# Grouped mixes, batch 0's maxima in the stack rows, and a reordered first step and tail in a gated cross-attention block

**Profile.** One profiled execution on the slowest core, in us unless ns is written; L12 is line 12 of the kernel. 1 busy time (PEld: TensorE's weight loads), 2 busy tenths in 40 slices (PEclk: granted clock), 3 DMA queues, 4 the chain that ended last, 5 costly groups with the idle time before them and its releaser, 6 DMA issues.

```text
span 228.5 us, 4989 instructions
## 1 busy us (share of the span) xinstructions
PE 188.7 (83%) x1841; PEld 115.7 (51%) x1849; DVE 161.3 (71%) x488; ACT 137.4 (60%) x240; POOL 73.3 (32%) x87
## 2 busy tenths in 40 slices
PE   8899885898997989888999999899979987761404
PEld 8555454345653456446656665665545564441202
DVE  2763571574989468987996889599789968249481
ACT  2336652451484298749777977887795588582340
POOL 6051647033149201860173128015511301301210
PEclk9999996758999599999999999999999999795575
DMA  5656999840114320451145225204500000000000
GB/s 171 215 146 176 295 232 354 202 130 19 52 55 125 87 66 3 134 134 41 45 133 136 83 56 150 63 21 128 137 20 3 4 6 17 0 10 8 0 18 18
DMA packets 19267, 21.11 MB, mean 92 GB/s; under 512 B 2388, under 2 KB 17172, under 8 KB 18988
## 3 DMA queue, kind: packets, MB, share of 16 engines
q1 hardware_dynamic: 18786, 20.60, 32.4%
q10 hardware_dynamic: 458, 0.20, 0.3%
HBM read 7.84 MB, written 0.82 MB: 38 GB/s over the span
## 4 chain that ended last, share of the span: by engine, by line
PE 53%; DVE 22%; issue 9%; DMA 5%; SPq 4%; ACT 4%; POOL 1%; POOLq 0%; DVEq 0%; ACTq 0%
PE ps_m L1288 8%; PE ps_o L1415 8%; PE ps_m L1312 8%; PE ps_s L1336 6%; PE ps_t L1393 6%; DVE mx L908 6%; DVE hb L1040 3%; PE ps_m L1300 3%; PE ps_m L1476 3%; PE ps_m L1440 2%; DMA w_sb<-wT 2%; DMA stk_q<-parts 2%; SPq L417 2%; PE ps_m L1459 2%; DVE yo L1048 1%
## 5 line engine op out<-in xcount | busy, mean ns | idle before, releaser
L683 ACT ACTIVATE pr<-ps_t 128x400 f32<-128x400 f32 (+1 forms) x96 | 47.5, 502 | 36.0 <-PE ps_t L1393 35.6
L908 DVE TENSOR_REDUCE mx<-ps_s 100x1 f32<-100x361 f32 x112 | 54.3, 525 | 4.4 <-PE ps_s L1336 3.1
L1415 PE MATMUL ps_o<-pr,va 128*32 128x100 f32 (+1 forms) x768 | 36.8, 270 | 3.0 <-ACT pr L683 2.9
L1336 PE MATMUL ps_s<-stk_k,stk_q 96*128 96x361 bf16 x112 | 33.0, 343 | 6.0 <-DVE mx L908 3.0
L1393 PE MATMUL ps_t<-stk_q,stk_k 98*128 98x100 bf16 (+1 forms) x384 | 33.4, 214 | 0.0
L1415 PEld LDWEIGHTS ps_o<-pr,va 128*32 128x32 f32 (+1 forms) x768 | 15.7, 111 | 28.9 <-issue 22.8
L1393 PEld LDWEIGHTS ps_t<-stk_q,stk_k 98*128 98x128 bf16 (+1 forms) x384 | 22.1, 100 | 13.4 <-issue 7.6
L1288 PE MATMUL ps_m<-ctx_sb,w_sb 128*128 128x361 f32 x64 | 24.9, 518 | 0.3 <-DMA ctx_sb<-ctxT 0.3
L1312 PE MATMUL ps_m<-w_sb,ctx_sb 128*128 128x256 f32 (+1 forms) x88 | 25.1, 413 | 0.0
L554 POOL TENSOR_TENSOR xb<-x,b2g 100x256 f32<-100x256 f32 x8 | 5.8, 728 | 55.3 <-DVE mvf L998 55.3
L633 ACT ACTIVATE kqf<-ps_m,col_sb 128x361 f32<-128x361 f32 x16 | 9.0, 564 | 18.0 <-PE ps_m L1288 18.0
(11 more groups left out here) (189 smaller groups left out, 324.9 us busy)
## 6 DMA issues: line engine op xcount, KB each, us to landing
stk_k<-parts SPq DMA_DIRECT2D x42, 180.5 KB, 2.8
stk_q<-parts SPq DMA_DIRECT2D x46, 64.0 KB, 2.4
ctx_sb<-ctxT SPq DMA_DIRECT2D x8, 361.0 KB, 3.7
stk_k<-parts SPq DMA_DIRECT2D x12, 90.2 KB, 2.2
w_sb<-wT SPq DMA_DIRECT2D x4, 256.0 KB, 5.1
w_sb<-w1T SPq DMA_DIRECT2D x1, 1024.0 KB, 9.7
w_sb<-w2T SPq DMA_DIRECT2D x1, 1024.0 KB, 7.2
out<-yo SPq DMA_DIRECT2D x8, 100.0 KB
```

What stands on the lines that cost most here:

```text
L683: nc.scalar.activation(pr[0:KEYS[c], u % 3, :], ps_t[0:KEYS[c], u % 2, 0:G * LQ], ACT.Exp, scale=SCALE).then_inc(exp_done, 1)
L908: V.reduce_max(mx[:, s:s + 1], ps_s[0:LQ, s % 3, 0:LK], AX_X).then_inc(s_read, 1)
L1336: MM(ps_s[:, s % 3, 0:LK], stk_q[0:TR, b % RING, s, :], stk_k[0:TR, b % RING, s, :], start=True, stop=True).then_inc(s_full, 1)
L1415: last = MM(ps_o[32 * j:32 * j + 32, g * LQ:(g + 1) * LQ], va[0:KEYS[c], b % 2, c, s, :], pr[0:KEYS[c], u % 3, j * LQ:(j + 1) * LQ], start ...
```

**Starting point.**

- median of 3 runs: 238.75 us (231.78 to 240.81)
- profiled execution, its time: 231.83 us
- its span in the profile: 228.5 us
- PE (TensorE) busy: 188.7 us, 83%
- DVE (VectorE) busy: 161.3 us, 71%
- ACT (ScalarE) busy: 137.4 us, 60%
- POOL (GpSimd) busy: 73.3 us, 32%
- granted TensorE clock, mean: 0.907 of full speed

**Reference program.**

```python
# x (8, 100, 256), ctx (8, 361, 256)
q, k, v = LN(x) @ wq.T + bq, ctx @ wk.T + bk, ctx @ wv.T + bv
attn = softmax(q k^T / 4)                      # 16 heads of 16
x = x + tanh(g_xattn) * ((attn v) @ wd.T + bd)
h = gelu(bitlinear(LN(x), w1, b1))             # 256 -> 1024
x = x + tanh(g_ffn) * bitlinear(h, w2, b2)     # 1024 -> 256
# bitlinear(x, w, b) = act_quant(rmsnorm(x)) @ weight_quant(w).T + b
```

**Modification.** The mixes of batches 1 to 6 are issued in groups of four units, and their `scores_k` and `exps` in pairs, with six buffers `pr` instead of three; the feed-forward products of these steps sit at later units. Batch 0's negated maxima are transposed into partitions 96 and 97 and copied into the stack rows, and its product with the row of ones is gone. Batch 1's keys and queries are split separately, with the queries' first part on GpSimd, and loads of weights, `tanh` and the sums of the weights move later. In the last step and tail, batch 7's first feed-forward part goes ahead of batch 6's factor, its rounding is on VectorE, batch 5's last product has a bank of its own, the last half is split 3 to 5, and TensorE has 18 products (`fill`) of 512 columns that nothing reads.

```diff
@@ -36,6 +36,8 @@
 NC = len(KEYS)
 G = 4
 UNITS = (NH // G) * NC
+MIXES = 4
+EXPS = 6
 QP = P
...
         nm = sb("nm", [LQ, MR, NH], BF16)
         nmT = sb("nmT", [MR * NH, LQ], BF16)
-        nm0 = sb("nm0", [LQ, NH, MR], BF16)
-        nm0T = sb("nm0T", [MR, NH // G, G * LQ], BF16)
+        nm0 = sb("nm0", [LQ, NH, TR + MR], BF16)
         va = sb("va", [P, 2, NC, NH, 32])
...
@@ -279,13 +282,13 @@

         K_AT, XT_AT, Q_AT = 1, 2, 3
         P0_AT, STEPS_AT, P1_AT = 4, 6, 8
-        V0_AT, V1_AT, Q1T_AT, H0_AT, H1_AT, Q2T_AT = 5, 6, 6, 7, 8, 9
+        V0_AT, V1_AT, Q1T_AT, H0_AT, H1_AT, Q2T_AT = 5, 6, 8, 9, 10, 11
         LATER = 2

         HEADS_BY = [0, 0, 1, 2, 3, 5, 6, 7, 9, 11, 13, 16, 16]

...
                 self.names = [name for name, there in [
-                    ("Vb", n == 0), ("m1", n == 0), ("m0", n == -1), ("K0", n <= 0), ("xT", n == -2), ("Q", n == -2),
-                    ("K1", kqv), ("xT", kqv and n != -2), ("m2", n == 0), ("Q", kqv and n != -2),
-                    ("V01", maxs and attn), ("m3", n == 0), ("ws1", n == 1),
+                    ("Vb", n == 0), ("m1", n == 0), ("m0", n == -1), ("V01", n == 0), ("K0", n <= 0), ("xT", n == 0), ("xT", n == -2),
+                    ("Q", n == -2), ("m2", n == 0), ("K1", kqv), ("xT", kqv and n not in (-2, 0)),
+                    ("Q", kqv and n != -2),
+                    ("V01", maxs and n > 0), ("m3", n == 0), ("ws1", n == 1),
                     ("q1T", up), ("h0", up), ("h1", up), ("q2T", down), ("Kn", self.ahead), ("ws0", n == 0), ("V2", maxs and attn),
-                    ("rawT", attn), ("y", down), ("cnT", attn), ("dense", attn)] if there]
+                    ("rawT", attn), ("y", down and n < NB - 1), ("cnT", attn), ("dense", attn)] if there]
                 self.v_heads = 0 if n == 0 else HEADS_BY[V1_AT + 1]

...
         TAIL = Step(NB, at)
         TAIL.names = ["y6", "y7"]
-        FH, HCH = F // 2, FCH // 2
+        FH = F // 2
+        SPLIT = [(0, 3), (3, FCH)]
+        FILL = (8, 4, 6)

...
             def stack(b, part):

-                sp.wait_ge((p0_done, p1_done, p2_done)[part], b + 1)
+                if b == 1:
+                    sp.wait_ge((key_part, key_part1, key_part2)[part], 3)
+                else:
+                    sp.wait_ge((p0_done, p1_done, p2_done)[part], b + 1)
                 if part == 0 and b >= RING:
                     sp.wait_ge(t_full, UNITS * (b - RING + 1))
                 for t in rows_of(part, 0):
                     sp.dma_start(stk_k[t:TR:NT, b % RING].rearrange("d h k -> d (h k)"), parts[:, part, 0:CH * LK]
                                  ).then_inc(stacked[b % RING], 16)
+                if b == 1:
+                    sp.wait_ge((p0_done, p1_done, p2_done)[part], b + 1)
                 for t in rows_of(part, 1):
                     sp.dma_start(stk_q[t:TR:NT, b % RING].rearrange("d h k -> d (h k)"), parts[:, part, CH * LK:CH * KQ]
                                  ).then_inc(stacked[b % RING], 16)
...
                     stack(b + 2, 2)
                 if b == -1:
+                    sp.dma_start(row_sb[:, D:R1], rows[D:R1].partition_broadcast(P)).then_inc(s_row, 16)
+                    sp.dma_start(w1_sb[:, :, :], w1T).then_inc(s_w1, 16)
                     sp.dma_start(w_sb[:, 3], wT[:, 3]).then_inc(s_wd, 16)
-                    sp.dma_start(w2_sb[:, :, :], w2T).then_inc(s_w2, 16)
-                    sp.dma_start(row_sb[:, R1:R1 + F], rows[R1:R1 + F].partition_broadcast(P)).then_inc(s_b1, 16)
                 if st.maxs and b >= 0:
                     maxima(b + 1, st)
+                if b == 0:
+                    sp.dma_start(row_sb[:, R1:R1 + F], rows[R1:R1 + F].partition_broadcast(P)).then_inc(s_b1, 16)
+                    sp.dma_start(w2_sb[:, :, :], w2T).then_inc(s_w2, 16)
...
+            def second_split(st):
+
+                q = slice(CH * LK, CH * KQ)
+                k = slice(0, CH * LK)
+                gp.wait_ge(key_part2, 2)
+                gp.wait_ge(key_part, 3)
+                nc.gpsimd.tensor_tensor(res[:, k], kqf[:, 1, k], parts[:, 0, k], ALU.subtract).then_inc(key_res, 1)
+                gp.wait_ge(first_stacked, FIRST_STACKS)
+                gp.wait_ge(free[st.bank("Q")], st.before("Q") + 1)
+                nc.gpsimd.tensor_copy(parts[:, 0, q], kqf[:, 1, q]).then_inc(p0_done, 1)
+                gp.wait_ge(p0_done, 2)
+                nc.gpsimd.tensor_tensor(res[:, q], kqf[:, 1, q], parts[:, 0, q], ALU.subtract).then_inc(r1_done, 1)
+                gp.wait_ge(key_part1, 3)
+                nc.gpsimd.tensor_tensor(parts[:, 2, k], res[:, k], parts[:, 1, k], ALU.subtract).then_inc(key_part2, 1)
+                gp.wait_ge(p1_done, 2)
+                nc.gpsimd.tensor_tensor(parts[:, 2, q], res[:, q], parts[:, 1, q], ALU.subtract).then_inc(p2_done, 1)

...
@@ -571,12 +599,8 @@
                     first_split(st)
                     return
                 if b == -1:
-                    gp.wait_ge(k0_part2, 2)
-                    residue(1, 1)
-                    residue(1, 2)
+                    second_split(st)
                     x_roots()
-                    gate_biases()
...
                 gp.wait_ge(six_steps, 1)
                 nc.gpsimd.tensor_scalar(q2[:, :], hq[:, :], 1.0, -ROUND, ALU.mult, ALU.add).then_inc(six_q2, 1)

-                gp.wait_ge(factors, NB)
-                link(nc.gpsimd.tensor_scalar(xq[:, :], xc[:, :], fct[:, 1, 3:4], ROUND, ALU.mult, ALU.add))
-                nc.gpsimd.tensor_scalar(q1[:, :], xq[:, :], 1.0, -ROUND, ALU.mult, ALU.add).then_inc(q1_ready, 1)
                 gp.wait_ge(y_ready, NB - 2)
                 x1_bias(NB - 1)
                 gp.wait_ge(last_steps[0], 1)
                 gp.wait_ge(six_turned, 1)
-                nc.gpsimd.tensor_scalar(q2[:, 0:FH], hq[:, 0:FH], 1.0, -ROUND, ALU.mult, ALU.add
-                                        ).then_inc(last_q2[0], 1)
+                at_ = slice(SPLIT[0][0] * P, SPLIT[0][1] * P)
+                nc.gpsimd.tensor_scalar(q2[:, at_], hq[:, at_], 1.0, -ROUND, ALU.mult, ALU.add).then_inc(last_q2[0], 1)

             for st in STEPS:
                 step(st)
...
+            def second_keys_part0(st):
+
+                k = slice(0, CH * LK)
+                act.wait_ge(free[st.bank("K0")], st.before("K0") + 1)
+                act.wait_ge(free[st.bank("K1")], st.before("K1") + 1)
+                act.wait_ge(first_stacked, FIRST_STACKS)
+                act.wait_ge(late_part0, LATE_PART0)
+                nc.scalar.activation(parts[:, 0, k], kqf[:, 1, k], ACT.Copy).then_inc(key_part, 1)
+
+            def second_keys_part1():
+
+                k = slice(0, CH * LK)
+                act.wait_ge(key_res, 3)
+                wait_stacks(act, 0)
+                nc.scalar.activation(parts[:, 1, k], res[:, k], ACT.Copy).then_inc(key_part1, 1)
+
+            def second_queries_part1():
+
+                q = slice(CH * LK, CH * KQ)
+                act.wait_ge(r1_done, 2)
+                nc.scalar.activation(parts[:, 1, q], res[:, q], ACT.Copy).then_inc(p1_done, 1)

             def exps(b, u):
                 c = u % NC

                 act.wait_ge(t_full, UNITS * b + u + 1)
                 act.wait_ge(pv_done, UNITS * b + u + 1)
-                nc.scalar.activation(pr[0:KEYS[c], u % 3, :], ps_t[0:KEYS[c], u % 2, 0:G * LQ], ACT.Exp,
+                nc.scalar.activation(pr[0:KEYS[c], u % EXPS, :], ps_t[0:KEYS[c], u % 2, 0:G * LQ], ACT.Exp,
                                      scale=SCALE).then_inc(exp_done, 1)

...
             def first_maxima(g, st):

                 ps = given(act, st, f"m{g}").bitcast(BF16)
-                nc.scalar.activation(nm0T[:, g, :], ps[0:MR, 0:G * LQ], ACT.Copy).then_inc(free[st.bank(f"m{g}")], 1)
+                first = FIRST[g * G]
+                nc.scalar.activation(stk_q[TR:TR + MR, 0, first:first + 2 * G - 1:2, 0:LQ],
+                                     ps[TR:TR + MR, 0:G * LQ].rearrange("r (h q) -> r h q", q=LQ), ACT.Copy
+                                     ).then_inc(free[st.bank(f"m{g}")], 1)

...
                 for u in range(UNITS):
                     if b == 0 and u % NC == 0 and u > 0:
                         first_maxima(u // NC, st)
-                    if st.attn:
+                    if st.grouped and st.kqv and u == XT_AT:
+                        xT_evict(b + 2, st)
+                    if st.grouped and u == Q1T_AT:
+                        q1T_evict(st)
+                    if st.grouped and u % 2 == 0:
+                        exps(b, u)
+                        exps(b, u + 1)
+                    elif st.attn and not st.grouped:
...
                         part1(b + 2)
-                    if st.down and u == st.place(STEPS_AT):
+                    if st.down and u == (STEPS_AT if st.grouped else STEPS_AT + LATER):
                         to_steps(b - 2)
-                    if st.up and u == st.place(Q1T_AT):
```

(238 more changed lines are left out.)

138 lines of the change are left out of this document (66 added, 72 removed).

**Outcome.** The kernel after takes 216.27 us (median of 4 runs, 216.12 to 216.71), against 235.3 us before (median of 4, 231.78 to 240.81). The profiled execution takes 216.32 us, its span is 214.5 us, 14.0 less than before, and the mean granted clock is 0.964 instead of 0.907.

A forecast was written before the change was run, and what follows sets the result against it. TensorE was taken to bound steps 1 to 6, with VectorE close behind. Savings of 11, 3.5 and 4 us sum to 18.5, giving 213 us from 231.8 or 220 from the median; 218 was chosen between, range 209 to 229.

The forecast's parts named there:

- largest term: Steps 1 to 6: grouping the mixes takes each step to 19 us, 1.8 less, 11 us in all.
- grouping the mixes in steps 1 to 6: Steps 1 to 6: about 11 separate groups become three, 4.4 us of TensorE a step; 1.8 come through, 11 us in all.
- the start: Step 0: twelve ones-row products go (3 to 5 us), stacks' wait may shorten; part eaten by later work, 3.5 us saved.
- the tail: Tail: batch 7 first, without a factor chain and GpSimd hop ahead; filling may hold the clock up; 4 us saved.
- a sixth of the grouping's 11: Step 1: one of the six grouped steps, each forecast to save 1.8 us.
- The failed step: Steps 1 to 6: a mix behind another saves 0.21 + 0.36, about 0.55 us; 8 x 0.55 = 4.4 us of TensorE.
- the next limit: Steps 1 to 6: VectorE works 17.3 us a step and cannot be packed fully, so a step takes 19 us.
- The rival named for a slower kernel: Steps 1 to 6: groups wait 1.3 us for their last exponential, 23 us, giving about 243 us; slower had chance 0.02.
- The two pieces of the forecast: Step 0: twelve ones-row products go, 3 to 5 us; the wait for batch 1's stacks may shorten a microsecond or two.
- the filling products: Tail: they may hold the clock up, as part of the 4 us saved there.

**Why the prediction was right in its total and wrong in its largest term.**

The prediction said 218 us in 209 to 229, and the kernel took 216.3. It got there by a sum of 18.5 us: 11 from grouping the mixes in steps 1 to 6, 3.5 from the start, 4 from the tail. The profiled span fell by 14.0 us, and the parts were others. The total came out close by luck: the largest term had the wrong sign, and the start and step 1, for which it had 3.5 us and a sixth of the grouping's 11, gave 13.9.

**The main cause.** The gain is the start and step 1, not the grouping. To the end of step 0 the kernel went from 53.73 to 44.57 us, in step 1 from 26.25 to 21.53, in the tail from 27.37 to 24.37, while steps 2 to 6 went up from 103.92 to 106.73. With the mixes of steps 1 to 6 back in their old order and places and all else changed, the kernel ran at 0.925 of the time before (0.915 to 0.935), the whole change at 0.933 (0.931 to 0.936). The kernel before with the grouping and its late places alone ran at 1.016 (1.007 to 1.025), but most of that is not the grouping: in its trace the grouped steps 1 to 6 took 131.01 us instead of 130.17, and the start, ahead of them, 58.04 instead of 53.73, since batch 1's stacks landed 3.4 us later there.

**Grouping (forecast -11 us, measured +0.8 to +2.0 in steps 1 to 6).** Alone it took these steps from 130.17 to 131.01 us, and on top of the rest of the change from 126.21 to 128.26. The failed step is this one: a mix behind another saves 0.55 us, a step has 8 such places, so 4.4 us of TensorE, of which 1.8 come through. Two things were wrong in it.

- 0.36 us of the 0.55 was idle time of the *weight load* of the mix. TensorE's products ran on meanwhile: in steps 3 and 4 before, the idle time ahead of the mix's products was 0.0. Products were busy 20.00 us in a step of 20.85 before and 19.16 and 18.91 after, so about 1 us of busy time was saved, not 4.4. A switch does cost something: 8 mix products took 0.38 us alone and 32 in a row 0.90, not four times 0.38. The Trainium skill, in TensorEngine Tiling (Array Packing), Key Properties, says that changing the tiling mode drains the engine; these rows fit that.
- What was saved did not come through, because VectorE's program stood right behind TensorE as a limit. With the feed-forward products at their early units, steps 3 and 4 took 41.39 us grouped and 41.70 ungrouped. When each maximum was cut from 525 to 338 ns, by taking it over half of the keys, they took 39.18 grouped and 40.99 ungrouped. The forecast had named VectorE as the next limit and still allowed 1.8 us a step; it allowed 0.15.

Most of the loss came from the later places that went with the grouping. They put the second half of the hidden layer behind all 16 maxima on VectorE; the next keys waited for its bank (2.3 us in two steps), and the last four mixes stood behind those keys. This cost 2.5 us in steps 3 and 4 (43.87 against 41.39 with the early places). Step 6 lost 1.8 us (21.29 against 19.48): TensorE waited 1.97 us for a maximum there, and its clock was 0.50 for about 3 us behind it. With the grouping alone the same step had the same wait, kept its clock at 1.00 and took 19.70. Step 5 gained 0.9 us (19.16 against 20.05). The rival named for a slower kernel, that groups wait for their last exponential, did not come: no idle time ahead of a mix's products after is put down to ScalarE.

**The start (forecast -3.5 us, measured -9.2).** The two pieces of the forecast were there: twelve products with the row of ones are gone, and the wait for batch 1's stacks shrank from 2.35 to 1.13 us. The size fell short by 5.7 us. The forecast took the clock as given and had nothing for the work that was moved ahead of the wait. Before, from the landing of the stacks to the end of step 0, TensorE's granted clock was 0.62 of full speed (at the half level, 1.2 of 2.4 GHz, in long parts), and that stretch took 16.78 us. After, the clock stayed at 1.00, and the stretch took 9.51 us with less work in it; the same four products for the next keys took 2.53 us there before and 1.39 after. A mean of 0.62 means about 12.8 us at the half level, so the clock can have cost 6.4 us at most (an estimate, by which work at half the clock takes at most twice as long).

Two pieces are shown by single traces. Six traces with the changed start end step 0 at 43.34 to 45.49 us. With the twelve products with the row of ones put back, it ended at 48.50. With batch 1's values put back behind the wait it ended at 47.03, where the wait was 2.53 us and the clock 0.84 from 36 to 46 us. A clock held at 1.00 is not needed for the gain: four of the six had 0.81 to 0.84 in this stretch. The rest goes with the earlier issue of the stacks by the separate split of keys and queries (last issue at 29.63 us instead of 31.53), which was not tried by itself. Whether filling the wait alone would have held the clock stays open, since in the traced run of the kernel before with 14 more products in that wait the stacks landed 2.3 us later, and a wait of 2.44 us came behind the filling.

The clock fell behind waits, but the length of one wait does not decide: after the wait of 1.13 us it stayed at 1.00, while with the row of ones put back it fell to 0.50 although no wait ahead of that was longer than 0.86 us. The Trainium skill, in TensorE: Matmul & The Clock Gate, part 1, says that the clock gate opens and closes by how busy the engine has been recently; these rows fit that, and do not show more.

**Step 1 (in the forecast only as a sixth of the grouping, measured -4.7 us).** Ungrouped, with the rest of the change, step 1 took 22.30 us; with the grouping alone it took 26.08. So most of this, too, is not the grouping. It is in large part the clock, 0.88 in this step before and 1.00 after: with the product with the row of ones put back and all else of the change in place, the step had a clock of 0.85 and took 24.57 us, 3.0 more than the 21.53 after. Before, VectorE stood in one operation on a single column, TensorE was busy for only 0.74 us from 70 to 72 us, and the clock was 0.50 from 74 us on. Timeline of before:

```profile
67.13 1.90 POOL L544 TENSOR_SCALAR w1q<-wt 128x2048 bf16<-128x2048 f32 x1
...
68.40 2.52 DVE L1112 TENSOR_TENSOR wdeq<-wmean,tg 128x1 f32<-128x1 f32 x1
...
68.99 1.92 POOL L530 TENSOR_TENSOR res<-kqf,parts 128x978 f32<-128x978 f32 x1
```

The operation has two operands in SBUF. It began while one GpSimd operation ran and ended as the next one ended, at 70.9 us. The change moved it: it ran at 71.2 us, behind the end of step 1, and took 0.16 us. No run moved it alone, so its share of the 4.7 us is argued, not shown.

**The tail (forecast -4 us, measured -3.0).** Right in kind. The forecast held the filling products to be part of it; no gain of theirs shows. Without them the tail took 24.57 us at a clock of 0.65, with them 24.37 at 0.83, and step 7 and the tail together took 40.43 us without them against 39.49 to 44.60 in seven traces with them. In the chain of waits after, from 194.3 to 202.6 us VectorE's short operations set the time, not TensorE. What is left for the gain is the reordering, which takes batch 6's factor out of batch 7's path; no run undoes it by itself, so this is argued, not shown.

**What to carry to other kernels.**

Read the idle time of TensorE from its products, never from its weight loads, and price a saving on the busiest engine only up to the load of the next one: here 20.0 us in 20.85 on TensorE hid a VectorE program that allowed 0.15 us less. When products are moved for the sake of grouping, look at what the moved ones free, and who stands behind them in the same program. A wait in the start costs more than its length if the clock falls after it, so compare the granted clock of each stretch before summing durations.

**What the runs showed of the hardware that was not expected.**

- In two places of these traces a VectorE operation with two SBUF operands stood still for as long as GpSimd worked. In the kernel after, an operation on 100x16 elements took 1.89 us beside a GpSimd operation of 1.90 us:

```profile
86.77 1.90 POOL L572 TENSOR_SCALAR w2q<-wt 128x2048 bf16<-128x2048 f32 x1 [2.23 <-DVE wt L1168]
86.79 1.89 DVE L963 SCALAR_TENSOR_TENSOR nm<-mx,nm 100x16 bf16<-100x16 f32 x1
```

  In a step without that collision it took 0.18 us (108.38 us in the same trace). The other place is the operation on 128x1 elements above, 2.52 us beside two GpSimd operations in a row. The Trainium skill, in SBUF — State Buffer, section "SBUF: two separate sides", says that the pair of ports shared by VectorE and GpSimd is locked for a whole instruction; both places agree.
- The landing of the same stacks varied by up to 3.4 us between kernels that issued the last of them within 0.8 us of each other: issued at 31.53, 31.34 and 30.78 us, they landed at 36.95, 39.25 and 40.32. The DMA share between 34 us and the landing was 1.11, 1.09 and 1.08, so DMA was as busy in all three, and what set the landing stays open.
